# Two H-transform tiles behind the first mix, and one W-transform tile ahead of the inverse along W, in a four-layer spectral kernel

## The diff under test

The last two of the 27 tiles of the H transform (tiles 25 and 26, both of the third kind) are issued behind the mix of step 0 instead of ahead of it; ScalarE reads out its one of the two at its step 1. The second product of step 0 waits for tiles up to 24, that of step 1 for all. The first of the 24 W tiles of the next unit is issued ahead of the wait that stands before `rows`, and `w_transform` then begins with tile 1. The W tiles use banks 7, 6, 3, 4 in place of 6, 7, 4, 5, and their waits for the banks of `rows` follow that: tile 2 for chunk 13, tile 3 for chunk 14.

```diff
--- before.py
+++ after.py
@@ -56,6 +56,8 @@
 N_STEP = (NLAYER + 1) * N_G
 N_TILE = 3 * N_COMPLEX + 2 * N_G
 N_B = 3 * N_G
+
+LATE_B = range(N_B - 2, N_B)
 N_C = CB // 4
 POS = np.array([0, HALF] + list(range(1, HALF)))
 RING = 8
@@ -260,7 +262,7 @@
         stored = [sem(f"stored{r}") for r in range(RING)]
 
         def a_bank(j):
-            return bank[:, (6, 7, 4, 5)[j % 4], :]
+            return bank[:, (7, 6, 3, 4)[j % 4], :]
 
         def b_bank(j):
             return bank[:, (j + 5) % 8, :]
@@ -488,10 +490,12 @@
         def _(pe):
             mm = pe.matmul
 
-            def w_transform(u):
+            def w_transform(u, tiles):
                 pe.wait_ge(x_ready, (u + 1) * NCHUNK)
-                for j in range(N_A):
-                    if j == 2:
+                for j in tiles:
+                    if j == 2 and u:
+                        pe.wait_ge(rows_ready, u * NCHUNK + (DRAINED - 3))
+                    if j == 3:
                         pe.wait_ge(rows_ready, u * NCHUNK + (DRAINED - 2))
                     if j >= 4:
                         pe.wait_ge(a_taken, u * N_A + (j - 3))
@@ -499,9 +503,9 @@
                         last = mm(a_bank(j)[:, i * P:(i + 1) * P], X[:, 4 * j + i, :], mat["dft_w"], start=True, stop=True)
                     last.then_inc(a_done, 1)
 
-            def h_transform(u):
+            def h_transform(u, tiles):
                 pe.wait_ge(a_taken, u * N_A + N_A)
-                for j in range(N_B):
+                for j in tiles:
                     if j == 3:
                         pe.wait_ge(rows_ready, u * NCHUNK + DRAINED)
                     g, t = b_tile(j)
@@ -555,6 +559,9 @@
                 n = first_tile(s)
                 pe.wait_ge(o1_ready, u * N_TILE + first_tile(s + 1))
                 if n == 0:
+                    for e in range(2):
+                        pe.wait_ge(b_taken[e], u * b_copies(N_B - 1, e) + b_copies(LATE_B[0] - 1, e))
+                if s == 1:
                     for e in range(2):
                         pe.wait_ge(b_taken[e], (u + 1) * b_copies(N_B - 1, e))
                 if n + tiles(s) > MLP_BANKS:
@@ -666,6 +673,8 @@
                     if s >= 1:
                         last.then_inc(round_done, 1)
                         mlp_rounds(u, s - 1)
+                    else:
+                        h_transform(u, LATE_B)
                 for s in range(N_COMPLEX, N_STEP + 1):
                     if s < N_STEP:
                         wait_for_mix(u, s)
@@ -720,6 +729,8 @@
                         last = mm(c_bank(j)[:, i * P:(i + 1) * P], ZT[:, 4 * j + i, :], mat["idft_h"],
                                   start=True, stop=True)
                     last.then_inc(c_done, 1)
+                if u + 1 < n_unit:
+                    w_transform(u + 1, range(1))
                 for e in range(2):
                     pe.wait_ge(c_taken[e], (u + 1) * (N_C // 2))
 
@@ -739,10 +750,11 @@
             pe.wait_ge(const_loaded, 16)
             pe.wait_ge(zeros_set, 2)
             for u in range(n_unit):
-                w_transform(u)
+
+                w_transform(u, range(1 if u else 0, N_A))
                 if u:
                     rows(u - 1, TAIL)
-                h_transform(u)
+                h_transform(u, range(LATE_B[0]))
                 layers(u)
                 inverse(u)
                 rows(u, range(NCHUNK if u + 1 == n_unit else TAIL[0]))
@@ -759,9 +771,17 @@
                     last = act.activation(v, v, ACT.Identity, bias=hprm[0:CB, col:col + 1])
                 last.then_inc(re_bias_added, 1)
 
+            def take_tiles(u, tiles):
+                for j in tiles:
+                    if b_engine(j) == 0:
+                        act.wait_ge(b_done, u * N_B + (j + 1))
+                        take_b(copy, j, 0)
+
             def layers(u):
                 for s in range(N_STEP):
                     g, layer = s % N_G, s // N_G
+                    if s == 1:
+                        take_tiles(u, LATE_B)
                     if g == 0:
                         if s < N_COMPLEX:
                             act.wait_ge(w_ready, u * NLAYER + (layer + 1))
@@ -799,10 +819,7 @@
                     copy(T4[0:NSUM, 2:KW, 1, 4 * j:4 * j + 4], taken[:, KW:P, :]).then_inc(a_taken, 1)
                 if u:
                     odd_rows(u - 1, TAIL[:-1])
-                for j in range(N_B):
-                    if b_engine(j) == 0:
-                        act.wait_ge(b_done, u * N_B + (j + 1))
-                        take_b(copy, j, 0)
+                take_tiles(u, range(LATE_B[0]))
                 for r in range(4):
                     act.wait_ge(stored[r], u * STORES[r] + 1)
                 layers(u)
```

## What the kernel has to compute

```python
def layer(x, w1, b1, w2, b2):                     # layers 0, 1, 2
    xh = rfft2(x, axes=(1, 2)).reshape(B, H, W // 2 + 1, 8, 96)
    o1r = relu(xr @ w1[0] - xi @ w1[1] + b1[0])
    o1i = relu(xi @ w1[0] + xr @ w1[1] + b1[1])
    o2r = o1r @ w2[0] - o1i @ w2[1] + b2[0]
    o2i = o1i @ w2[0] + o1r @ w2[1] + b2[1]
    y = softshrink(o2r, 0.01) + 1j * softshrink(o2i, 0.01)
    return irfft2(y, s=(H, W), axes=(1, 2)) + x

def layer3(x, w1, b1, w2, b2):
    f = fft2(x, axes=(1, 2), norm='ortho')
    Xk = (f.real - f.imag)[:, :, :W // 2 + 1]
    o2 = relu(Xk @ w1[0] + b1[0]) @ w2[0] + b2[0]
    return ifft2(softshrink(o2, 0.01), s=(H, W), axes=(1, 2), norm='ortho').real + x
```

## The kernel as it stood

| | |
|---|---|
| median of 3 runs | 5197.15 us (5196.52 to 5200.01) |
| profiled execution: its time, its span | 5199.2 us, 5197.4 us |
| TensorE matmul (PE) busy | 5101.5 us, 98% |
| VectorE (DVE) busy | 3298.6 us, 63% |
| GpSimd (POOL) busy | 2748.3 us, 53% |
| ScalarE (ACT) busy | 1878.9 us, 36% |
| share of PE in the chain that ended last | 93% |
| granted TensorE clock | 1.0 |

### Profiler output for the unedited kernel

The page is one execution under the profiler, slowest core; times in us unless marked ns, Lnnn a source line. Parts: engine busy times, 40 slices in busy tenths (PEclk is TensorE's granted clock), DMA queues, the critical chain, the costliest instruction groups (busy, mean ns, idle before and its releaser), DMA issues.

```text
span 5197.4 us, 110048 instructions
## 1 busy us (share of the span) xinstructions
PE 5101.5 (98%) x45296; PEld 3113.3 (60%) x45296; DVE 3298.6 (63%) x5917; ACT 1878.9 (36%) x3633; POOL 2748.3 (53%) x2228
## 2 busy tenths in 40 slices
PE   6999999999999999999999999999999999999999
PEld 4575565755657466574665746647566475664755
DVE  5675756756567565675666666566675656756566
ACT  2252332524325243252432424324243342433424
POOL 3826628266282753817538174481844818358163
PEclk9999999999999999999999999999999999999999
DMA  4022140221402214022140311403123140231203
GB/s 111 14 68 57 26 104 15 71 54 26 108 11 71 54 26 108 11 71 54 26 108 14 80 41 38 96 18 90 27 52 82 25 96 15 64 70 26 56 5 74
DMA packets 583289, 281.14 MB, mean 54 GB/s; under 512 B 551440, under 2 KB 557584, under 8 KB 582800
## 3 DMA queue, kind: packets, MB, share of 16 engines
q1 hardware_dynamic: 582800, 274.09, 22.9%
HBM read 122.23 MB, written 100.66 MB: 43 GB/s over the span
## 4 chain that ended last, share of the span: by engine, by line
PE 93%; DVE 5%; issue 1%; ACT 1%; DMA 0%; SPq 0%; POOL 0%; DVEq 0%; POOLq 0%
PE bank L525 59%; PE bank L499 7%; PE bank L720 7%; PE bank L516 5%; PE bank L734 3%; PE bank L736 3%; PE bank L646 3%; PE bank L709 3%; PE bank L519 2%; DVE S L827 2%; PE bank L652 2%; DVE S L829 1%; ACT O L781 0%; DMA T<-x 0%; DVE S L304 0%
## 5 line engine op out<-in xcount | busy, mean ns | idle before, releaser
L525 PE MATMUL bank<-S,M 64*64 64x512 f32 (+2 forms) x15552 | 1808.4, 549 | 25.5 <-ACT O L781 25.2
L525 PE MATMUL bank<-O,M 64*64 64x512 f32 (+2 forms) x15552 | 1813.5, 549 | 0.0
L456 POOL TENSOR_SCALAR S<-S,prm 128x1024 f32<-128x1024 f32 (+5 forms) x912 | 1735.3, 1910 | 0.0
L781 ACT ACTIVATE O<-bank,prm 128x512 f32<-128x512 f32 (+2 forms) x1296 | 790.7, 646 | 2219.1 <-PE bank L525 2197.3
L827 DVE SCALAR_TENSOR_TENSOR S<-bank,prm,S 128x512 f32<-128x512 f32 (+2 forms) x1152 | 832.9, 723 | 1160.0 <-PE bank L525 1160.0
L525 PEld LDWEIGHTS bank<-S,M 64*64 64x64 f32 x15552 | 811.5, 132 | 862.6 <-issue 845.2
L525 PEld LDWEIGHTS bank<-O,M 64*64 64x64 f32 x15552 | 810.8, 132 | 728.0 <-issue 693.6
L829 DVE SCALAR_TENSOR_TENSOR S<-bank,prm,S 128x512 f32<-128x512 f32 (+2 forms) x1152 | 839.6, 729 | 40.6
L449 POOL TENSOR_TENSOR mark<-const 1x1 f32<-1x1 f32 x432 | 88.1, 204 | 1181.6 <-PE bank L525 1180.9
L424 POOL TENSOR_TENSOR w_in<-w_in,const 128x768 f32<-128x768 f32 x16 | 23.5, 1468 | 1058.9 <-DMA par_in<-par 1058.9
L753 ACT ACTIVATE T<-bank 65x260 f32<-65x260 f32 (+2 forms) x1216 | 399.6, 394 | 232.1 <-DVE T L921 147.3
(11 more groups left out here) (70 smaller groups left out, 4543.1 us busy)
## 6 DMA issues: line engine op xcount, KB each, us to landing
T<-x SPq DMA_DIRECT2D x64, 768.0 KB, 8.6
T<-x SPq DMA_DIRECT2D x32, 1536.0 KB, 14.5
out<-ring_own SPq DMA_DIRECT2D x256, 192.0 KB, 3.2
out<-O SPq DMA_DIRECT2D x240, 192.0 KB, 3.2
ring_own<-S SPq DMA_DIRECT2D x336, 128.0 KB, 2.4
w_in<-w SPq DMA_DIRECT2D x48, 384.0 KB, 3.1
ring_own<-S SPq DMA_DIRECT2D x48, 80.0 KB, 2.1
ring_own<-S SPq DMA_DIRECT2D x48, 64.0 KB, 2.0
```

The costliest lines, as they stand in the source:

```text
L456: last = pool.tensor_scalar(v, v, q[:, col:col + 1], None, ALU.add)
L525: return mm(o[c * NB:(c + 1) * NB], m[r * NB:(r + 1) * NB, col:col + NB], v[r * NB:(r + 1) * NB], start=start, stop=stop)
L781: act.activation(O1[s % 2][0:rows, t, 0:n], mix_bank(t)[0:rows, 0:n], ACT.Relu, bias=bias).then_inc(o1_ready, 1)
```

## Measured

Change in run time: -0.54%.

The changed kernel takes 5170.09 us (median of 6 runs, 5168.57 to 5172.0) against 5197.73 us of the kernel before (6 runs): 27.6 us less, ratio 0.9946, 95% interval 0.9934 to 0.9959. The profiled execution took 5172.0 us with a span of 5170.2 us, at a granted clock of 0.999.

The account below looks back on a forecast made before the run. TensorE, busy for 98% of the span, was taken to bound the kernel, so only idle time could be won: 23 us from the late H tiles plus 4 us from the early W tile, 27 us, giving 5170 us (5163 to 5181).

Parts of the forecast that it names:

- The gap and the filler: Between a unit's first two mixes: two late H tiles, 1.56 us, fill the 1.56 us wait; net 23 us in 16.
- The switch of shapes: At the late H tiles: an added switch of operand shapes costs about 0.1 us, leaving 1.45 us a unit.
- The early W tile and its give-back: Ahead of `rows`: 0.905 us tile covers 0.88 us wait, fifth W tile waits 0.6 us; net 4 us in 15.
- The strongest other side: Late read-outs on ScalarE and shape switches each add TensorE waits of 1.5 us or more: about 5220 us; slower 0.02.

## Review

### Why the prediction was right

The prediction gave 5170 us with a range of 5163 to 5181 us; the kernel took 5170.09 us. The main cause of the measured 27.6 us is that TensorE, busy for 98% of the span, had two idle gaps in each of the 16 units, and work that it had to do anyway was moved into them. The larger part is the wait between the first and the second mix of a unit, 1.56 us, filled with two tiles of the transform along H (H tiles) of 1.53 us: with these tiles alone late and all else as before, the kernel took 22.7 us less (5175.61 against 5198.28 us).

**The gap and the filler.** A mix is the first product of a step, and O1 is what ScalarE reads out of it. The prediction held that the second mix waits for the read-out of the first one's banks, and that the two late tiles, 1.56 us, fill that wait. In the changed kernel the H tiles of their kind that stay ahead of the first mix take 5.83 us in place of 7.36 us, so the filler measured 1.53 us. The number of late tiles was varied to see whether the gain follows the length of the filler:

| late H tiles | filler | wait for O1 left | from first to second mix | less than before |
|---|---|---|---|---|
| none (W tile alone early) | 0 | 24.9 us in 16 | 6.08 us | 5.2 us |
| one | 0.66 us | 12.2 us in 16 | 6.07 us | 15.1 us |
| two (the change) | 1.53 us | none | 6.13 us | 27.6 us |
| three | 2.4 us | none | 7.00 us | 27.4 us |

The fillers are read from how much shorter the H transform is in each trace. All four rows have the W tile early. The times are against 5198.28 us, that of two tiles against 5197.73 us. The first tile wins 9.9 us (0.66 x 16 = 10.6), the second 12.5 us (13.1 us between the two medians themselves; (0.87 - 0.06) x 16 = 13.0), the third nothing: its 0.87 us appears in full between the mixes. This is the mark of a filled wait. If the earlier start of the first mix, of ScalarE's and GpSimd's work on it, or of other transfers had been what counts, or overlap in general, the third tile, with which the first mix starts yet 0.87 us earlier, would have won more.

In every kernel here both mixes use banks 0 to 2, so the second has to wait for the read-out of the first, and the wait was filled and not taken away. The Trainium skill, "PSUM — Partial Sum Buffer", section "PSUM bank collisions raise a hardware error", says that TensorE may not write a bank while another engine reads the same quadrant of it, and that software has to order the two; no run here lets them overlap, so none shows it. Whether other banks for the second mix would remove the wait was not tested.

The late tiles start at 409.78 us, behind the first mix, and the second mix starts only behind them; with three late tiles it starts 1.2 us after ScalarE's read-outs had ended. So a filler has to stand ahead of the waiting matmul in the program, and one that is too long delays it. The Trainium skill, "TensorE: Matmul & The Clock Gate", section "The mechanism", says that matmuls start and end strictly in program order. The timelines agree.

**The switch of shapes.** The prediction took 0.1 us a unit for the added switch between operand shapes. Mix to mix is 6.13 us in place of 6.07 us, and the net of this part is 1.47 us a unit against 1.45 us predicted. 16 x 1.47 = 23.5 us; alone it measured 22.7 us. The 0.06 us is not the price of the switches, but what was left of it. From the start of the late tiles to the second mix it is 1.68 us (409.78 to 411.46), of which the tiles themselves are 1.53 us, so the switches took about 0.15 us. The gap, from start to start, was 6.07 - 4.45 = 1.62 us (the late tiles start 4.45 us behind the first mix), 0.06 us more than the 1.56 us that the profile calls idle. So the filler was 0.03 us shorter than predicted, the gap 0.06 us longer and the switches 0.05 us dearer; that the net came within 0.02 us is in part luck.

**The early W tile and its give-back.** The prediction held that the first tile of the next unit's transform along W (a W tile), 0.905 us, fills the wait of 0.88 us ahead of the rows, the inverse along W, but that TensorE then comes to the fifth W tile before the first tile's bank is read out and loses 0.6 us, 0.3 us net in each of 15 units. Measured: the fifth tile starts 0.57 us behind the end of the fourth, the W transform behind the rows is 0.31 us shorter (21.25 against 21.56 us), and the W tile alone won 5.2 us, not the 13 us of the wait that it fills. The reason was tested: the first tile's read-out stood behind the join of the last chunk of rows in VectorE's own order. With that read-out moved into the middle of the rows on VectorE and ScalarE, and TensorE's order and banks left alone, the wait was gone, the W transform was another 0.59 us shorter, and the kernel took 5162.93 us, 35.9 us less than before (5198.78 us). The new order of banks therefore held nothing up.

**The strongest other side** of the prediction, new waits of 1.5 us or more a unit behind late tiles' read-outs on ScalarE and extra switches, did not come about. With three late tiles ScalarE even has two read-outs ahead of the second O1, and TensorE shows no wait for it: in that timeline ScalarE is the one that waits, 3.13 us for TensorE, before it reads out the second mix.

**What is not settled.** The late tiles alone won 22.7 us where the trace of one unit gives 23.5 us, and the moved read-out won 8.2 us (7.2 us between the two medians themselves) where 8.6 us were expected. These differences are less than the spread of the runs and were not pursued.

### What to carry to other kernels

When the busiest engine waits a fixed time for its own result to be read out, look for work that it must do anyway and that needs neither the result nor the bank, and put just so much of it ahead of the waiting instruction: the gain in the tests here was about the smaller of the filler and the wait (one tile 15.1, two 27.6, three 27.4 us, 5.2 us of each from the W tile). Work that runs earlier on the producer freed its bank no earlier until its read-out moved too: follow the moved tile's bank to its next user and see behind what the reader stands, in the reader's own order (5 us of a possible 13 us came, and 8 us more with the read-out moved). Price each part from start times in the timeline, and vary the amount moved to test which wait was filled.

### What the runs showed of the hardware

The list of waits understates what a wait of TensorE costs. At the fifth W tile of the changed kernel, which waits for the first one's bank, it shows 0.32 us of idle time, 4.9 us in 15, while the start came 0.57 us late, 8.6 us in 15; the other 0.25 us counts as busy, in the modelled end of the matmul before. The busy time points the same way: 5107.1 us with that wait, 5102.1 us once it is gone (the first tile's read-out moved into the rows), for the same 45296 matmul records (5.0 us; 15 x 0.25 = 3.8). At the second mix it is 1.56 us against 1.62 us from start to start. The Trainium skill, "Perfetto Trace Analysis", section "Tensor Engine Instruction (MATMUL, LD_WEIGHTS)", says that the end of a TensorE record is estimated and not observed; these numbers agree. Read a delay from start to start.

When the early W tile's read-out was moved, VectorE's two reads (0.42 and 0.43 us) and ScalarE's two copies (0.65 us together) went into the rows, where VectorE stood idle for 0.27 us in each chunk, without any cost to TensorE: the rows, which use three pairs of banks in turn, took 19.27 us with and without them.
